# A new order for the stretch before an attention loop: the first head pair fed from SBUF, layer-norm statistics and the query split moved, two last units given to ScalarE

**Trace summary.** How to read it: one execution, slowest core, us unless ns; L and a number is a source line. 1 busy time by engine, 2 the same in 40 slices (tenths; PEclk the granted TensorE clock), 3 DMA queues, 4 the chain that set the end, 5 groups by cost and what they waited for, 6 DMA issues and landing times.

```text
span 869.6 us, 13859 instructions
## 1 busy us (share of the span) xinstructions
PE 799.5 (92%) x5557; PEld 202.8 (23%) x5557; DVE 764.3 (88%) x1560; ACT 720.1 (83%) x538; POOL 41.4 (5%) x71
## 2 busy tenths in 40 slices
PE   3966989999999999999999999998999999999998
PEld 2640111111111111111111111111111111146665
DVE  6855989999999999999999999999999999986444
ACT  2666999999999999999999999999999999833221
POOL 5640000000000000000000000000000000010000
PEclk9996999999999999999999999999999999999999
DMA  8663300100010001000100010001000001000000
GB/s 204 138 155 126 109 38 1 50 13 2 1 51 12 1 2 52 11 1 2 55 7 1 1 60 2 2 1 61 2 2 1 5 1 44 1 1 25 24 24 24
DMA packets 23147, 28.48 MB, mean 33 GB/s; under 512 B 4570, under 2 KB 18686, under 8 KB 22282
## 3 DMA queue, kind: packets, MB, share of 16 engines
q1 hardware_dynamic: 23086, 27.63, 11.0%
HBM read 20.04 MB, written 6.91 MB: 31 GB/s over the span
## 4 chain that ended last, share of the span: by engine, by line
DVE 38%; PE 28%; ACT 26%; DMA 3%; issue 2%; POOL 1%; SPq 1%; DVEq 0%; POOLq 0%
DVE ctx_in L890 18%; ACT probs L636 14%; ACT probs L631 10%; PE banks L1218 8%; DVE ctx_in L873 7%; PE banks L1188 7%; DVE probs L895 5%; PE banks L1361 3%; PE banks L1353 3%; PE banks L1355 3%; DVE ctx_in L879 3%; DVE ctx_in L884 3%; DMA kparts_dram<-probs 2%; ACT probs L627 2%; DVE probs L931 1%
## 5 line engine op out<-in xcount | busy, mean ns | idle before, releaser
L1218 PE MATMUL banks<-probs,v_all 128*9 128x512 f32 x3200 | 419.3, 597 | 7.5 <-DVE ctx_in L919 7.5
L631 ACT ACTIVATE probs<-banks 128x2048 f32<-128x2048 f32 x200 | 374.9, 1874 | 5.7 <-PE banks L1188 5.7
L890 DVE SCALAR_TENSOR_TENSOR ctx_in<-ctx_in 128x512 f32<-128x512 f32 x501 | 343.5, 686 | 4.6
L636 ACT ACTIVATE probs<-banks 128x1536 f32<-128x1536 f32 x200 | 290.5, 1453 | 33.1 <-PE banks L1188 25.1
L1188 PE MATMUL banks<-qaug,kaug 52*128 52x512 bf16 x1600 | 274.9, 388 | 36.3 <-ACT probs L636 12.7
L1188 PEld LDWEIGHTS banks<-qaug,kaug 52*128 52x128 bf16 x1600 | 61.6, 94 | 445.2 <-ACT probs L636 186.5
L873 DVE TENSOR_SCALAR ctx_in<-banks 128x512 int32<-128x512 f32 x167 | 114.8, 687 | 33.4 <-PE banks L1188 33.0
L895 DVE SCALAR_TENSOR_TENSOR probs<-ctx_in 128x512 f32<-128x512 f32 x167 | 114.1, 683 | 0.0
L1218 PEld LDWEIGHTS banks<-probs,v_all 128*9 128x9 f32 x3200 | 47.9, 88 | 139.4 <-issue 117.3
L879 DVE TENSOR_SCALAR ctx_in<-ctx_in 128x512 int32<-128x512 int32 x167 | 70.1, 420 | 0.0
L884 DVE TENSOR_SCALAR ctx_in<-ctx_in 128x512 int32<-128x512 int32 x167 | 70.0, 419 | 0.0
(11 more groups left out here) (134 smaller groups left out, 273.0 us busy)
## 6 DMA issues: line engine op xcount, KB each, us to landing
kparts_dram<-probs SPq DMA_DIRECT2D x12, 384.0 KB, 11.8
kaug<-kparts_dram SPq DMA_DIRECT2D x14, 300.2 KB
ctx_in<-ctx SPq DMA_DIRECT2D x4, 832.0 KB, 9.9
kaug<-kparts_dram SPq DMA_DIRECT2D x14, 200.1 KB
nT<-w_up SPq DMA_DIRECT2D x8, 256.0 KB, 2.6
qaug<-qparts_dram SPq DMA_DIRECT2D x12, 128.0 KB
kaug<-kparts_dram SPq DMA_DIRECT2D x14, 100.1 KB
wdown<-w_down SPq DMA_DIRECT2D x1, 1024.0 KB, 8.0
```

Source lines behind the costliest of these rows:

```text
L631: nc.scalar.activation(probs_a[g % 4].rearrange("p (b n) -> p b n", n=BANK), banks[:, 0:4, :], ACT.Exp, scale=EXP_SCALE).then_inc(a_done, 1)
L636: nc.scalar.activation(probs_b[g % 4][:, 0:3 * BANK].rearrange("p (b n) -> p b n", n=BANK), banks[:, 4:7, :], ACT.Exp, scale=EXP_SCALE).th ...
L890: nc.vector.scalar_tensor_tensor(poly[k % 2], frac[k % 2] if first else poly[k % 2], EXP_D[d], frac[k % 2], ALU.add, ALU.mult).then_inc(vc ...
L1218: return nc.tensor.matmul(banks[32 * unit:32 * unit + VW, 7, :], v_all[:, tile, 2 * u + unit // QC, :], unit_probs, start=first, stop=Fals ...
```

**Timings so far.**

| what | value |
|---|---|
| median of 3 runs | 870.96 us (870.9 to 872.81) |
| the profiled execution's own time | 871.77 us |
| its span | 869.6 us |
| busy: PE, DVE, ACT, POOL | 799.5, 764.3, 720.1, 41.4 us |
| TensorE's granted clock, 40 slices of 21.7 us | `9996999999999999999999999999999999999999` |
| landing of a `kparts_dram<-probs` store, median | 11.8 us |

**Task.**

```python
def _L0_xattn_ref(query, context, context_mask, ...):
    qn = _layernorm(query, qn_w, qn_b)
    cn = _layernorm(context, cn_w, cn_b)
    q = _split_heads(qn @ Wq.T + bq)
    k = _split_heads(cn @ Wk.T + bk)
    v = _split_heads(cn @ Wv.T + bv)
    logits = jnp.einsum('bhqd,bhkd->bhqk', q * SCALE, k)
    logits = jnp.where(mask[:, None, None, :], -jnp.inf, logits)
    attn = jax.nn.softmax(logits, axis=-1)
    out = jnp.einsum('bhqk,bhkd->bhqd', attn, v)
    return out.transpose(0, 2, 1, 3).reshape(B, Lq, DIM) @ Wo.T + bo
x = x + _L0_xattn_ref(_layernorm(x, axis=-1), ctx_1024, mask_BxS2_bk0, ...)
x = x + _L0_ffn_ref(_layernorm(x, axis=-1), ...)
```

**Change tried.** Five things move. The statistics of key group 2 come ahead of the first chunk's split, and group 3's follow at once. VectorE's split of the queries, four operations in a row ahead of chunk 0, is spread behind chunks 3 to 6. Pair 0's query rows and its first run of keys are copied from `qpart` and `kpart` straight to `qaug` and `kaug`, 12 transfers each; the other pairs' queries still go through DRAM, later, without pair 0. Small loads (`rest_block`) leave the start of SyncE's list. ScalarE takes the lone units of steps 198 and 199 (it had 197 already).

```diff
-    return g % 6 == 5
+    return g % 6 == 5 or g >= ALL_STEPS - 3
...
+            def take_queries():
+                for hh in range(2):
+                    for a, row in Q_ROWS:
+                        r = HALF * hh + row
+                        sp.dma_start(qaug[r:r + HEAD, 0, :], qpart[HEAD * hh:HEAD * hh + HEAD, a, :]).then_inc(first_queries, 16)
...
+            def take_run():
+                lo, hi = RUNS[0]
+                sp.wait_ge(parts_made, hi)
+                for hh in range(2):
+                    for b, row in K_ROWS:
+                        r = HALF * hh + row
+                        sp.dma_start(kaug[r:r + HEAD, 0, run_keys(0)].rearrange("d (k n) -> d k n", n=BANK),
+                                     kpart[HEAD * hh:HEAD * hh + HEAD, lo:hi, b, :]).then_inc(keys_part[0], 16)
...
+            for i in range(4):
+                store_keys(i)
             load_mask()
+            take_run()
+            for i in range(4, 7):
+                store_keys(i)
             sp.wait_ge(qpart_ready, 1)
+            take_queries()
             sp.dma_start(qparts_dram.rearrange("a f n -> f a n"), qpart).then_inc(qparts_stored, 16)
-            store_keys(0)
-            store_keys(1)
-            load_queries(0)
-            store_keys(2)
-            store_keys(3)
-            load_queries(1)
-            store_keys(4)
-            store_keys(5)
-            load_run(0)
-            for i in range(6, 11):
+            for i in range(7, 11):
                 store_keys(i)
             load_run(1)
             for i in range(11, CHUNKS):
                 store_keys(i)
+            sp.wait_ge(qparts_stored, 16)
+            load_queries(0)
+            load_queries(1)
             load_run(2)
...
             affine(1)
+            deviations(4, 2 * STAT_T, STAT_T, eps_ln, 1.0)
             evacuate(0)
...
                 if i == 4:
-                    deviations(4, 2 * STAT_T, STAT_T, eps_ln, 1.0)
-                if i == 7:
                     deviations(5, 3 * STAT_T, STAT_T, eps_ln, 1.0)
...
-            chain(nc.vector.tensor_copy(qpart[:, 0, :], qT))
-            chain(nc.vector.tensor_tensor(q_rest, qT, qpart[:, 0, :], ALU.subtract))
-            chain(nc.vector.tensor_copy(qpart[:, 1, :], q_rest))
-            chain(nc.vector.tensor_tensor(qpart[:, 2, :], q_rest, qpart[:, 1, :], ALU.subtract))
+            key_stats(2)
             split_chunk(0)
-            key_tiles(2, 0, 5)
+            key_scales(2)
+            key_tiles(3, 0, 4)
...
+            key_scales(3)
+            dve.wait_ge(q_ready, QC)
+            nc.vector.tensor_copy(qpart[:, 0, :], qT).then_inc(q_split, 1)
...
+            nc.vector.tensor_tensor(qpart[:, 2, :], q_rest, qpart[:, 1, :], ALU.subtract).then_inc(qpart_ready, 1)
...
-            pe.wait_ge(qaug_loaded, 16 * 2 * QUERY_DMAS)
+            pe.wait_ge(first_queries, 16 * 2 * QUERY_DMAS)
...
-                            pe.wait_ge(keys_part[r], 16 * KEY_DMAS)
+                            pe.wait_ge(keys_part[r], 16 * KEY_DMAS * (2 if r == 0 else 1))
...
+                    if u == 1:
+                        pe.wait_ge(qaug_loaded, 16 * 2 * QUERY_DMAS)
```

More of the change, by code:

```diff
@@ L221, in build @@
         qpart_ready = sem("qpart_ready")
+        q_split = sem("q_split")
         qparts_stored = sem("qparts_stored")
         qaug_loaded = sem("qaug_loaded")
+        first_queries = sem("first_queries")
         scale_ready = sem("scale_ready")
@@ L360, in _ @@
                 load_context(g)
[L361 to L364, removed]
             sp.wait_ge(ones_set, 2)
@@ L391, in store_keys @@
                              kpart[:, i, :, 0:n]).then_inc(kparts_stored[i], 16)
+            Q_ROWS = [(a, row + b * HEAD) for a, row, cnt in ((0, R_A1, PARTS), (2, R_A3, 1), (1, R_A2, 2)) for b in range(cnt)]
+            K_ROWS = [(b, row + b * HEAD) for row, cnt in ((R_A1, PARTS), (R_A3, 1), (R_A2, 2)) for b in range(cnt)]
+            def take_queries():
[3 more added lines that the diff above has]
+                        sp.dma_start(qaug[r:r + HEAD, 0, :], qpart[HEAD * hh:HEAD * hh + HEAD, a, :]).then_inc(first_queries, 16)
             def load_queries(hh):
-                sp.wait_ge(qparts_stored, 16)
-                at = HALF * hh
-                for a, row, cnt in ((0, R_A1, PARTS), (2, R_A3, 1), (1, R_A2, 2)):
+                for a, row in Q_ROWS:
+                    r = HALF * hh + row
                     src = qparts_dram[a].rearrange("(u k d) n -> k d u n", k=2, d=HEAD)[hh]
-                    for b in range(cnt):
-                        r = at + row + b * HEAD
-                        sp.dma_start(qaug[r:r + HEAD, :, :], src).then_inc(qaug_loaded, 16)
+                    sp.dma_start(qaug[r:r + HEAD, 1:, :], src[:, 1:, :]).then_inc(qaug_loaded, 16)
+            def take_run():
[3 more added lines that the diff above has]
+                    for b, row in K_ROWS:
+                        r = HALF * hh + row
+                        sp.dma_start(kaug[r:r + HEAD, 0, run_keys(0)].rearrange("d (k n) -> d k n", n=BANK),
+                                     kpart[HEAD * hh:HEAD * hh + HEAD, lo:hi, b, :]).then_inc(keys_part[0], 16)
             def load_shift(parts, done):
@@ L432, in _ @@
                 store_keys(i)
+            sp.wait_ge(qparts_stored, 16)
+            load_queries(0)
+            load_queries(1)
             load_run(2)
+            sp.wait_ge(fills_set, 3)
+            for j in range(4):
+                sp.dma_start(rest_block[32 * j:32 * j + 16, :],
+                             consts[32 * j:32 * j + 32:2, C_BLOCK:C_BLOCK + HEADS]).then_inc(rest_block_loaded, 16)
             for hh in range(2):
@@ L763, in _ @@
             key_stats(1)
+            key_scales(1)
+            dve.wait_ge(kb_summed, 1)
+            nc.vector.tensor_copy(kb_row[:], banks[0:1, 5, 0:DIM]).then_inc(kb_ready, 1)
             dve.wait_ge(mask_summed, 1)
@@ L767, in _ @@
             nc.vector.tensor_scalar(mask_row[:], mask_f[:], MASKED, None, ALU.mult).then_inc(mask_ready, 1)
[L768 to L771, removed]
-            chain(nc.vector.tensor_copy(qpart[:, 0, :], qT))
-            chain(nc.vector.tensor_tensor(q_rest, qT, qpart[:, 0, :], ALU.subtract))
-            chain(nc.vector.tensor_copy(qpart[:, 1, :], q_rest))
-            chain(nc.vector.tensor_tensor(qpart[:, 2, :], q_rest, qpart[:, 1, :], ALU.subtract))
-            dve.sem_inc(qpart_ready, 1)
+            dve.wait_ge(bias_projected, 1)
+            nc.vector.tensor_tensor(bo_b[:], bo_b[:], banks[:, 7, 0:DIM], ALU.add).then_inc(bo_ready, 1)
+            key_stats(2)
             split_chunk(0)
-            key_tiles(2, 0, 5)
+            key_scales(2)
+            key_tiles(3, 0, 4)
             third_part(0)
@@ L784, in _ @@
                                     block.unsqueeze(2).to_broadcast([P, HEADS, HEAD]), ALU.mult).then_inc(gram_set, 1)
-            key_tiles(2, 5, 9)
+            key_tiles(3, 4, 8)
             third_part(1)
             split_chunk(2)
-            key_tiles(2, 9, STAT_T)
+            key_tiles(3, 8, STAT_T)
             third_part(2)
             split_chunk(3)
[L791 to L794, removed]
+            key_scales(3)
+            dve.wait_ge(q_ready, QC)
+            nc.vector.tensor_copy(qpart[:, 0, :], qT).then_inc(q_split, 1)
             third_part(3)
             split_chunk(4)
-            key_tiles(3, 5, 9)
+            dve.wait_ge(q_split, 1)
+            nc.vector.tensor_tensor(q_rest, qT, qpart[:, 0, :], ALU.subtract).then_inc(q_split, 1)
             third_part(4)
             split_chunk(5)
-            key_tiles(3, 9, STAT_T)
+            dve.wait_ge(q_split, 2)
+            nc.vector.tensor_copy(qpart[:, 1, :], q_rest).then_inc(q_split, 1)
             third_part(5)
             split_chunk(6)
-            key_scales(3)
+            dve.wait_ge(q_split, 3)
+            nc.vector.tensor_tensor(qpart[:, 2, :], q_rest, qpart[:, 1, :], ALU.subtract).then_inc(qpart_ready, 1)
+            third_part(6)
+            split_chunk(7)
             dve.wait_ge(gram_projected, 1)
@@ L806, in _ @@
                                     qT.rearrange("p (c n) -> p c n", c=QC), ALU.mult).then_inc(gram_q_ready, 1)
-            third_part(6)
-            split_chunk(7)
             third_part(7)
             split_chunk(8)
+            third_part(8)
+            split_chunk(9)
             dve.wait_ge(range_summed, 1)
             nc.vector.tensor_reduce(small[0:HEADS, 7:8], banks[0:HEADS, 6:8, :], AX_XY, ALU.max).then_inc(range_ready, 1)
-            third_part(8)
-            split_chunk(9)
+            third_part(9)
+            split_chunk(10)
             dve.wait_ge(range_turned, 1)
@@ L822, in _ @@
             bounded = dve.value_load(flag[0:1, 0:1], min_val=0, max_val=1)
-            for i in range(10, CHUNKS):
+            for i in range(11, CHUNKS):
                 third_part(i - 1)
@@ L1131, in _ @@
             ins.then_inc(gram_projected, 1)
```

(18 more changed lines are left out.)

**Outcome.** Faster: a run takes 0.6% less time than it did.

The changed kernel takes 865.26 us (five runs, 864.44 to 866.75) against 870.9 us before (five runs, 868.51 to 872.81): a ratio of 0.994, 95% interval 0.9918 to 0.9961. That is 5.6 us faster, where 859 us, about 12 us faster, had been forecast. The profiled execution took 865.26 us with a span of 863.5 us.

A forecast was written before the change was run, and what follows sets the result against it. The stretch before the loop was taken as serial with it: last key part 8 to 9 us earlier, 5.28 us key wait cut to about 1, first score 12 us earlier; first-step effects cancelling, 859 us, range 854 to 865.5.

The forecast's parts named there:

- the forecast's 12 us: Before the loop: the first score would start near 57.5 us and not 69.70, 12 us earlier.
- these about cancel: First loop steps: a store wait growing to 2 or 3 us was set against a partly avoided slow clock, net about zero.
- the wait at step 3: Loop step 3: stores of chunks 11 and 12 stand behind the second key run; 1.08 us may become 2 or 3.
- a slow clock that is partly avoided: First loop steps: TensorE idles less, so its slow clock may be partly avoided; no separate size given.
- SyncE's issue time: SyncE before the loop: 24 small transfers at about 0.69 us each, 16.6 us in all, make query rows land late.
- its case for no gain: SyncE's queue: 24 copies and late stores keep first score near 69, step 3 waits 3 us, 872 us; same 0.06, slower 0.04.
- The wait for the keys: Before the first score: direct copies start once chunk 3 is split, so the 5.28 us wait for keys goes.
- The front stage: Before the loop: the last key part would come 8 to 9 us earlier, at about 56.5 us.
- these 9.6 us: Front stage: GpSimd's idle 5.44 and 4.19 us for statistics of groups 2 and 3 should go; about 1 us taken back.
- The first score's wait for the queries: Before the first score: query rows land near the end of the front stage, leaving a wait of about 1 us.
- The lone units given to ScalarE: End of the loop: TensorE goes from sum to sum without a gap, so moving two lone units brings nothing.

**Why the forecast was right in direction and wrong in size.**

**The main cause of the 5.6 us.** The change brought the first exponential forward by 9.77 us (70.77 to 61.00 us), and steps 3 and 4 gave back 3.7 us. They did so since SyncE issued the stores of chunks 11 and 12 at 68 us, though their last parts were made at 59.9. The memory of those chunks is needed at step 3, where TensorE waited 3.98 us. With these two stores issued ahead of six key loads, and nothing else altered, the kernel took 861.09 us, 4.2 us less, and the wait was gone. This is shown. So of the forecast's 12 us, which was all to come at the first score, 9.4 came there (69.70 to 60.34 us), and 3.7 did not last.

**The step that failed: "these about cancel".** The forecast let the wait at step 3 grow from 1.08 to 2 or 3 us and set against it a slow clock that is partly avoided, so that the loop's first steps cost nothing. The wait became 3.98 us, 2.9 more. The slow clock was not avoided: TensorE, busy for 1.82 us from 60 to 64, was granted 0.50 of full speed (1.2 of 2.4 GHz) from 64 to 80 us, about as long as before the change (70 to 84), and it stood idle for most of 72 to 76 us. The interval from step 4 to step 5 rose from 3.26 to 4.16 us, another 0.9. Together that is, within 0.1 us, the 3.7 us.

**SyncE's issue time was left out of the wait at step 3.** The forecast priced a small transfer at 0.69 us and 24 of them at 16.6 us, close to the measured 8.80 and 8.81 us for twelve each. Its sum charged them only to the queries' arrival; that they hold the queue for the stores too stood only in its case for no gain. With the first keys read back from DRAM instead, six issues in 3.99 us and not twelve in 8.80, the kernel took 861.1 us, 4.2 us less; its first exponential, at 60.92 us, was no later. So the direct copy of the keys brought nothing and cost time. The one traced execution of that kernel was its slowest, at 864.14 us, so most of these 4.2 us are measured but not seen in a trace.

**The wait for the keys went for another reason than the forecast gave.** The forecast let direct copies remove the wait of 5.28 us. Read back from DRAM, but issued from 39.8 us on, the keys landed at 48.6 us, 4.8 us after their last issue. Before the change the same loads were issued from 53.6 to 57.8 us and had all landed only at 69.6, 11.8 us after the last issue; the loads of all pairs' queries, issued from 37.6 to 45.8 us, were still landing until 62.45. So the trip was issued late and was slow as well, and in the new order of SyncE's list it is neither. No run puts the query loads back alone, so how much of the slowness was theirs is not shown.

**Issuing was the limit there, not moving data.** From 52 to 58 us of the changed kernel, while query copies of 16 KB were issued one behind the other, the DMA engines were only 0.13 busy. The Trainium skill says in "DMA: Bandwidth & Descriptors", section "Issuing engines are not separate DMA queues", that the sequencer's time to initiate a transfer is usually small relative to the transfer. This trace differs: with 24 copies of 16 to 32 KB it was the issuing that set the pace, 17.6 us of it on one engine.

**The front stage was over-counted.** GpSimd's waits for statistics, 5.44 and 4.19 us, did go, and from these 9.6 us the last key part was forecast 8 to 9 us earlier. It came 5.2 us earlier (65.1 to 59.9). TensorE's turns of chunks 2 to 12 tell it: from 23.77 to 57.22 us before, 24.50 to 52.57 after, so 33.45 us became 28.07, a gain of 5.4 and not 9.6. The idle time was not TensorE's: around the same two stretches before the change TensorE waited 1.77 and 2.33 us for VectorE, ahead of products of the range test, and only 0.2 us for GpSimd (its weight loads 1.9 us). With the range test left out the last turn came 2.65 us earlier still, so its products held the chunks too. But the last key part then came only 0.76 us earlier, and TensorE waited 4.1 us for ScalarE and not 1.1, while ScalarE stood 4.8 us for VectorE's statistics; so no single holder explains it, and how they share the rest stays open. Subtracting one engine's idle time assumed that nobody else would be waited for in the same places.

**What was right.** The first score's wait for the queries was forecast at about 1 us and measured 1.58. Earlier queries would have won at most 0.4 us, since ScalarE's table load ended at 60.61 and the first exponential started at 61.00. The lone units given to ScalarE brought nothing that the trace shows, as forecast: from the last run of 32 sums to the copy of the last pair's sums took 7.51 us before (761.72 to 769.23) and 7.51 after (755.56 to 763.07). No run puts them back alone.

**The early statistics are worth having.** With the statistics alone put back the kernel took 868.73 us, 3.5 us more, and its runs spread over 5.7 us. In the profiled one, the slowest, TensorE waited 6.3 us for GpSimd in the front stage, and its clock was granted at 0.73 and 0.58 in stretches of the front stage (36 to 42 and 48 to 54 us) where the kernel before and the changed kernel both had 1.00.

**What to carry to other kernels.**

Treat the engine that issues transfers as an engine with a timeline: list what each place in its queue delays, and put a store that frees memory ahead of loads that are needed later, even when it looks less urgent. Before a round trip through DRAM is replaced by direct copies, ask why the keys come late, whether they are issued late or land slowly behind other transfers, and count issues: six in place of twelve took 4.2 us less here. And read an idle gap's saving from the next thing that would be waited for in it, not from its length.

**What was unexpected in the hardware.**

With the range test left out, a subtraction of VectorE with both inputs in SBUF, 0.69 us as a rule, took 1.95 us while GpSimd's addition of 2.36 us ran. In the changed kernel two of GpSimd's tiles, 0.44 us each in the median, took 1.93 and 1.92 us beside the two subtractions of the query split on VectorE (1.24 us each, both inputs in SBUF). Beside a product of 1.21 us on VectorE with one input in PSUM its tiles kept their 0.44 us. The Trainium skill's "SBUF — State Buffer", section "Who interferes with whom", has such a rule: the two engines share a pair of ports, which is an exclusive lock, and a VectorE instruction with two SBUF inputs contends with a GpSimd instruction that reads SBUF. These durations agree with it.
